# Outputs of two groups with C stationary and the states moving, in a small language-model tower

### What is the reference?

```python
h = tok(x, positions, ...)              # (16, 128, 64)
h = h + ssm(layernorm(h))
h = h + ffn(layernorm(h))

def ssm(x):                             # states s[t] = A s[t-1] + B x[t], complex, 64 of them
    ...
    return (s @ (C_real + 1j * C_imag).T).real

def ffn(x):
    H = gelu(x @ W1 + b1)               # 64 -> 256
    probs = softmax(H @ Wg + bg)        # 8 experts
    e = argmax(probs)
    return probs[e] * (H @ Wd[e] + bd[e])
```

### Which lines change?

For groups 2 and 3 the roles of the operands are exchanged. C (128 x 64) is loaded as the stationary operand into one of two column tiles, and two sequences' states (256 columns) move through each tile; the result has the features on the partitions. ScalarE copies it to `hT`, and two transposes on TensorE put it into `layer_bank` as before. The two parts are steps of their own in TensorE's list, and `experts_high(0, 1)` stands between them for group 2, `hidden(2)` for group 3. `logits_back(0, 3)` moves behind `hidden(1)`, and `logits_back(1, 4)` behind `experts_high(1, 0)`.

```diff
+        lying = (bank[7][:, 2 * P:4 * P], state_bank[:, 2 * P:4 * P])
...
+            def lying_out(g):                                     # ScalarE
+                act.wait_ge(s_lying, g - 1)
+                act.copy(hT[:, g, :], lying[g - 2]).then_inc(s_lying_out, 1)
...
             gate_out(0)
             transposed_out(0, 3)
+            lying_out(2)
             normalise(1, 1)
             transposed_out(1, 1)
             normalise(1, 2)
...
             round_hidden(1)
             transposed_out(1, 2)
+            lying_out(3)
             hidden(2)
...
                 if n == 1 and g:                                  # TensorE, turn(n, g)
                     pe.wait_ge(s_H, KH * g)
+                    pe.wait_ge(s_lying_out, 1)
...
+            def outputs_lying(g):
+                pe.wait_ge(s_turned, g + 1)
+                if g == 2:
+                    pe.wait_ge(s_H, KH)
+                else:
+                    pe.wait_ge(s_drive, G)
+                for r, c in ((0, C_re), (1, neg_C_im[:, :])):
+                    for h in range(2):
+                        mm = pe.matmul(lying[g - 2][h * D:(h + 1) * D, :], c,
+                                       turned[:, g, r, h * 2 * P:(h + 1) * 2 * P], start=(r == 0), stop=(r == 1))
+                mm.then_inc(s_lying, 1)
+
+            def outputs_upright(g, routed):
+                pe.wait_ge(s_lying_out, g - 1)
+                pe.wait_ge(s_hb, g)
+                if routed:
+                    pe.wait_ge(s_lread, routed)
+                for c in range(2):
+                    mm = pe.transpose(layer_bank[:, c * P:(c + 1) * P], hT[:, g, c * P:(c + 1) * P], identity)
+                mm.then_inc(s_y, 1)
...
             turn(0, 3)
-            outputs(2)
+            outputs_lying(2)
             experts_high(0, 1)
-            logits_back(0, 3)
+            outputs_upright(2, 0)
             turn(1, 1)
             inputs_in(3)
             hidden(1)
+            logits_back(0, 3)
             experts_low(0, 0)
             experts_low(0, 1)
             gate(1)
             turn(1, 2)
-            outputs(3, 1)
+            outputs_lying(3)
             hidden(2)
+            outputs_upright(3, 1)
+            experts_high(1, 0)
             logits_back(1, 4)
-            experts_high(1, 0)
             gate(2)
```

More of the change, by code:

```diff
@@ L241, in tower @@
         s_y, s_hb = sem("s_y"), sem("s_hb")
+        s_lying, s_lying_out = sem("s_lying"), sem("s_lying_out")
         s_wd_split, s_H_split = sem("s_wd_split"), sem("s_H_split")
@@ L1017, in inputs_in, with outputs @@
                 mm.then_inc(s_v, 1)
-            def outputs(g, routed=0):
+            def outputs(g):
                 if g == 0:
@@ L1026, in outputs @@
                     pe.wait_ge(s_hb, g)
-                if routed:
-                    pe.wait_ge(s_lread, routed)
                 for j in range(GB):
```

### What does the profiler show before the change?

How to read it: one execution, slowest core, us unless ns; L and a number is a source line. 1 busy time by engine, 2 the same in 40 slices (tenths; PEclk the granted TensorE clock), 3 DMA queues, 4 the chain that set the end, 5 groups by cost and what they waited for, 6 DMA issues and landing times.

```text
span 111.9 us, 1981 instructions
## 1 busy us (share of the span) xinstructions
PE 97.3 (87%) x706; PEld 63.8 (57%) x710; DVE 92.0 (82%) x228; ACT 71.2 (64%) x126; POOL 54.4 (49%) x101
## 2 busy tenths in 40 slices
PE   5969999999998879599795599999999799999930
PEld 2348774255326367157565477976776477677610
DVE  0359999999999999999998699398999926488871
ACT  4604799999999999999579448156746606421000
POOL 7698998899999905005019254544005000000940
PEclk9999999999999999999999999999999999999997
DMA  4999900000000000000000000000000000000131
GB/s 130 223 246 401 336 15 0 3 0 0 0 0 9 3 0 0 0 0 6 0 0 0 0 0 6 0 0 0 0 3 6 0 0 0 0 0 0 42 97 48
DMA packets 3449, 4.40 MB, mean 39 GB/s; under 512 B 2288, under 2 KB 2544, under 8 KB 3312
## 3 DMA queue, kind: packets, MB, share of 16 engines
q1 hardware_dynamic: 3296, 4.17, 12.6%
q10 hardware_dynamic: 144, 0.12, 0.4%
HBM read 3.76 MB, written 0.52 MB: 38 GB/s over the span
## 4 chain that ended last, share of the span: by engine, by line
DVE 41%; PE 39%; DMA 6%; issue 5%; POOL 4%; ACT 2%; SPq 0%
PE pair L1070 20%; DVE bell L731 9%; DVE wave L674 8%; DVE angle L684 7%; PE bank L1032 7%; DMA ids<-x 6%; PE hid_pair L1043 4%; DVE angle L689 3%; PE pair L1077 3%; PE hid_pair L1053 2%; DVE angle L753 2%; DVE pair L810 2%; PE bank L1015 2%; DVE stats L743 1%; POOL var_eps L375 1%
## 5 line engine op out<-in xcount | busy, mean ns | idle before, releaser
L375 POOL TENSOR_SCALAR var_eps<-mean_var 128x4 f32<-128x4 f32 x8 | 3.2, 406 | 30.4 <-DVE mean_var L746 30.3
L810 DVE COPY_PREDICATED pair<-later,pair 128x256 f32<-128x256 int32 (+3 forms) x30 | 12.3, 409 | 6.2 <-PE pair L1070 5.5
L731 DVE SCALAR_TENSOR_TENSOR bell<-bell,scale_w,wave 128x512 f32<-128x512 f32 x16 | 13.9, 931 | 0.0
L1070 PE MATMUL pair<-wd_high,H_high 128*128 128x512 f32 x32 | 10.8, 420 | 0.0
L391 POOL TENSOR_TENSOR angle<-picked,prob 128x256 f32<-128x256 f32 x3 | 1.9, 617 | 17.3 <-DVE prob L834 17.3
L911 PE MATMUL pair<-warm 128*128 128x512 bf16 x39 | 9.9, 379 | 0.4 <-issue 0.3
L1070 PE MATMUL pair<-wd_low,H_high 128*128 128x512 f32 x32 | 10.0, 392 | 0.0
L519 ACT ACTIVATE bell<-hid_pair,sm 128x512 f32<-128x512 f32 x8 | 5.0, 681 | 7.3 <-PE hid_pair L1043 7.3
L674 DVE TENSOR_TENSOR wave<-dist,inv_width 128x2048 f32<-128x2048 f32 x4 | 9.4, 2357 | 0.0
L911 PE MATMUL hid_pair<-warm 128*128 128x512 bf16 x27 | 8.0, 450 | 1.5 <-POOL warm L290 1.3
L955 PE MATMUL pair<-h,w_sb 128*64 128x512 f32 x40 | 9.0, 597 | 0.0
(11 more groups left out here) (163 smaller groups left out, 231.1 us busy)
## 6 DMA issues: line engine op xcount, KB each, us to landing
ids<-x SPq DMA_DIRECT2D x2, 512.0 KB, 5.9
posb<-positions SPq DMA_DIRECT2D x1, 768.0 KB, 8.0
wd_sb<-wd SPq DMA_DIRECT2D x1, 512.0 KB, 11.0
out<-angle SPq DMA_DIRECT2D x4, 128.0 KB, 2.0
st_sb<-state SPq DMA_DIRECT2D x1, 328.0 KB, 8.3
w_sb<-w SPq DMA_DIRECT2D x1, 256.0 KB, 6.8
posb<-positions SPq DMA_DIRECT2D x1, 256.0 KB, 6.5
bd_sb<-bd SPq DMA_DIRECT2D x2, 128.0 KB, 9.6
```

The source lines that it names most:

```text
L731: ins = dve.scalar_tensor_tensor(out=bell[:, g, part], in0=bell[:, g, part], scalar=scale_w[:, s:s + 1], in1=wave[:, g, part], op0=ALU.mul ...
L810: return dve.copy_predicated(held[:, :, 0:n, 0, 0:D], repeat(later[:, g, 2 * h + rows.start:2 * h + rows.stop, first:first + n], 3, D), he ...
L1070: mm = pe.matmul(pair[h][:, jj, :], hidden_part[:, g % 2, k, cols], weights[:, k, :], start=False, stop=last and k == KH - 1)
```

### How long did it take before?

| what | value |
|---|---|
| time, median of two runs | 115.07 us |
| time of the profiled execution | 113.71 us |
| its span, first to last instruction | 111.9 us |
| granted TensorE clock, mean | 0.994 |
| TensorE matmul busy | 97.3 us, 87% of the span |
| VectorE busy | 92.0 us, 82% |
| ScalarE busy | 71.2 us, 64% |
| GpSimd busy | 54.4 us, 49% |
| chain that ended last | VectorE 41%, TensorE 39%, DMA 6%, issue 5% |

### Did it help?

Change in run time: +2.4%.

The changed kernel is slower; whether by more than 2% the interval leaves open. Its median is 119.44 us (11 runs, 117.12 to 122.86) against 115.71 us (10 runs, 114.21 to 120.67); the ratio is 1.0236, with a 95% interval of 1.0149 to 1.0323. The ratio leaves out executions that took over 1.5% longer than the fastest of their kernel, which is why it is smaller than the ratio of the two medians.

The account below looks back on a forecast made before the run. TensorE runs almost without a gap from 63 to 107 us, beside a slackless chain through the other engines. The sum 1.6 - 0.4 + 0.2, about 1.3 us late, went with a predicted 116.3 us, range 114.9 to 117.6.

Parts of the forecast that it names:

- The mechanism forecast: Groups 2 and 3: TensorE gets back 1.2 us in all, but group 2's late residual makes it wait at the gate.
- the two column tiles overlap: New outputs: eight passes take 0.9 us; without overlap 1.8 us each and 117.7 us, chance 0.20 for slower by over 2%.
- the size of the residual's delay: Group 2: transposes behind the second pair's first experts start the residual at about 74.4 us, 1.6 us late.
- The two small terms behind it: Group 3: some 0.4 us of its saving escapes the wait; its two transposes add 0.2 us before the next experts.

### Why was the prediction wrong?

The main cause of the slowdown is the place of one step in TensorE's list. The two transposes that hand the outputs of group 2 to VectorE's residual now stand behind 2.48 us of expert matmuls. From the residual a chain without slack runs through VectorE, GpSimd and ScalarE to the gate of group 1; TensorE reached that gate and waited 1.87 us for it. Counted from the gate of group 0, the residual of group 2 came at 7.09 us in place of 5.12 us, the gate of group 1 at 13.78 us in place of 11.81 us, and the end at 43.79 us in place of 41.86 us: 1.93 us of the 3.73 us between the two medians. With the transposes and the logits of group 0 moved back to where they can run at once, and both new output forms kept, the end was at 42.02 us and the ratio 0.9987 (0.9921 to 1.0053).

- The mechanism forecast was this one: TensorE saves time on the outputs, but the residual is late and the saving ends in a wait. The runs bear it out. With the old outputs and only the order changed, the gate of group 1 was 2.48 us late, the whole length of the experts.
- The forecast that the two column tiles overlap held: 0.9 us for the new outputs was forecast, and 1.01 us measured, against 1.73 us before. The Trainium skill, "TensorEngine Tiling (Array Packing)", section "When to Use Tiling", lists this exchange of stationary and moving operand, with two column tiles, where the moving operand has at most 64 columns. The trace agrees that it shortens the matmuls. The same page, section "PSUM Bottleneck", says that tiling does not speed up the copies out of PSUM. ScalarE's copy of the new outputs took 0.37 us, as long as its copy of the same size behind `turn`, which agrees; with the transposes right behind the new outputs TensorE waited 0.47 us for it.
- The step of the sum that failed is the size of the residual's delay, put at 1.6 us; it was 1.97 us. From the end of the experts at about 75.2 us the sum took off 0.9 us, which is how long the new outputs were to last. What they save is the difference to the old ones: 1.73 - 0.9 = 0.8 us by the forecast's own figures, and 1.73 - 1.01 = 0.72 us measured. With the measured saving the residual comes at 75.2 - 0.7 + 0.2 = 74.7 us, 1.9 us late.
- The two small terms behind it held in size. Group 3 was to hide 0.4 us and give 0.2 us back for its transposes; hidden group 2 was 1.63 us late after a gate that was 1.97 us late, so 0.34 us were hidden, and 0.3 us came back by the end. With group 3 alone changed the end was at 41.81 us, no different from 41.86 us. From the gate of group 1 to the end it was 30.0 us before and after, so the rest was the same work as before.
- So the forecast was a loss of 1.3 us, the trace's loss 1.93 us, or 1.7% of 115.71 us, within the interval of 1.0149 to 1.0323. The predicted 116.3 us also started from the two-run median of 115.07 us; ten runs gave 115.71 us. The measured median, 119.44 us, lies above the range of 114.9 to 117.6 us, and 1.8 us above 115.71 + 1.93 = 117.64 us.
- For these 1.8 us the sum had no term. It put TensorE's clock at nothing, without a reason, and the range left no room for it. In the profile after, 3.0 us were lost ahead of the changed code, with the granted clock at 0.50 from 66 to 68 us; the unchanged kernel, run again, had the clock at 0.52 there and lost 2.7 us by the same gate. In the eight profiles that gate starts at 67.67 and 67.86 us where the clock stayed at 1.00, and at 70.06 to 70.69 us where it fell. That part is no effect of the change, and it does not explain the 1.8 us, since executions of the unchanged kernel lose it too.
- What the 1.8 us are stays open. Five of the 11 executions of the changed kernel had mean clocks of 0.946 to 0.951 and took 119.27 to 119.82 us; of 24 executions of the unchanged kernel, run beside the experiments, none had a mean clock between 0.927 and 0.959. With the old outputs and only the order changed, the clock fell to 0.50 behind a wait of 1.90 us for the gate. So the new wait of 1.87 us may have lowered the clock in some executions of the changed kernel, but none with so low a mean clock was profiled: in the profile after, the clock stayed at 1.00 behind that wait, and with the logits alone moved back, behind a wait of 1.6 us, four executions had mean clocks of 0.966 to 0.970.
- Unseen was a second wait under the first. The change also moves the logits of group 0 behind hidden group 1, and VectorE's list has their routing ahead of the states of group 3. With the transposes alone moved forward TensorE waited 1.37 us for those states and the end was at 43.28 us; with the logits alone moved back it stayed at 43.80 us. Measured from 42.02 us, with both moved, the late logits by themselves cost 1.3 us and the late residual by itself 1.8 us, one lying over the other, so undoing one alone gave back 0.5 us or nothing.

### What carries over to other kernels?

When a step is split into a producer, a copy and a second producer, price the place of the second part in the engine's list by who waits for its result, and not by the engine time that the split saves: here a step that saved 0.72 us on the matmuls of group 2 made the kernel's second half 1.93 us longer. When a mended wait gives back less than its size, look for the wait under it in the new trace before the theory is dropped. Count from a common step right ahead of the change, so that what the execution lost earlier stays out of the comparison.

### What did the runs show of the hardware?

The granted clock of TensorE took two levels in these stretches, 1.00 (2.4 GHz) and 0.50 (1.2 GHz). After the same two waits of 1.1 us and 1.3 us near 62 to 65 us it stayed at 1.00 in the first profile of the kernel before and fell to about 0.5 in the second; after a wait of about 1.9 us it stayed at 1.00 in the changed kernel and fell to 0.50 in the one with the order alone. So a wait of that size did not decide by itself what the clock did. Six of the eight profiles on record show the first of these falls, among them one of the two of the unchanged kernel. Two column tiles side by side ran four matmuls of 256 columns in 1.01 us in the changed kernel, while one full-width tile took 0.87 us for the two of `inputs_in` of group 3 in the kernel before.
